# Another split of one elementwise product between VectorE and GpSimd in a selective-scan kernel

## What was changed

In the second slot of each chunk but the first (m % 4 == 1, 17 slots of 72), VectorE makes the drive of three channel blocks and GpSimd that of one; all other slots stay at two and two. The scan that waits for GpSimd's drive is then the fourth of that slot, not the third.

```diff
+        def on_vector(m):
+            return 3 if m >= NQ and m % NQ == 1 else 2
+
...
-                nc.vector.tensor_tensor(DB[m % 2][:, 0:2, :], DUREP[k % 2][:, 0:2, :],
-                                        BQ[:, 0, :].unsqueeze(1).to_broadcast([P, 2, T]), ALU.mult).then_inc(s_db, 1)
+                n = on_vector(m)
+                nc.vector.tensor_tensor(DB[m % 2][:, 0:n, :], DUREP[k % 2][:, 0:n, :],
+                                        BQ[:, 0, :].unsqueeze(1).to_broadcast([P, n, T]), ALU.mult).then_inc(s_db, 1)
...
-                if r == 2:
+                if r == on_vector(m):
                     dve.wait_ge(s_dbp, m + 1)
...
-                nc.gpsimd.tensor_tensor(DB[m % 2][:, 2:4, :], DUREP[k % 2][:, 2:4, :],
-                                        BS[m % 2][:].unsqueeze(1).to_broadcast([P, 2, T]), ALU.mult).then_inc(s_dbp, 1)
+                n = on_vector(m)
+                nc.gpsimd.tensor_tensor(DB[m % 2][:, n:4, :], DUREP[k % 2][:, n:4, :],
+                                        BS[m % 2][:].unsqueeze(1).to_broadcast([P, 4 - n, T]), ALU.mult).then_inc(s_dbp, 1)
```

## The program it belongs to

```python
def step(h, inputs):
    dt_t, B_t, C_t, u_t = inputs
    dA = jnp.exp(dt_t[:, :, None] * A)
    h = dA * h + (dt_t * u_t)[:, :, None] * B_t[:, None, :]
    y = jnp.einsum('bdn,bn->bd', h, C_t)
    return (h, y)
```

## Where the time went without the edit

| | |
|---|---|
| median of 3 runs | 577.17 us (576.94 to 584.11) |
| the profiled execution's own time | 581.63 us |
| its span in the trace | 579.8 us |
| VectorE (DVE) busy | 510.9 us, 88% |
| GpSimd (POOL) busy | 491.5 us, 85% |
| TensorE (PE) busy | 435.9 us, 75% |
| ScalarE (ACT) busy | 431.0 us, 74% |

### Its profile

How to read it: one execution, slowest core, us unless ns; L and a number is a source line. 1 busy time by engine, 2 the same in 40 slices (tenths; PEclk the granted TensorE clock), 3 DMA queues, 4 the chain that set the end, 5 groups by cost and what they waited for, 6 DMA issues and landing times.

```text
span 579.8 us, 6224 instructions
## 1 busy us (share of the span) xinstructions
PE 435.9 (75%) x1612; PEld 180.1 (31%) x1612; DVE 510.9 (88%) x545; ACT 431.0 (74%) x696; POOL 491.5 (85%) x148
## 2 busy tenths in 40 slices
PE   5737687868786479586888787787868795867695
PEld 3513142423332214142333232323323241322242
DVE  3449899989999999898999999999999999989443
ACT  2646969778788396969888888888788979866410
POOL 0039999999999599999999999999999999999600
PEclk9878797979889698898999799979998999979699
DMA  6199492937475619192939494857566675931100
GB/s 221 54 242 250 115 218 66 210 101 156 109 147 132 133 39 214 53 216 71 221 111 212 115 206 106 197 133 169 147 155 155 150 174 127 209 106 50 36 27 37
DMA packets 36810, 81.02 MB, mean 140 GB/s; under 512 B 5216, under 2 KB 7152, under 8 KB 34600
## 3 DMA queue, kind: packets, MB, share of 16 engines
q1 hardware_dynamic: 36632, 80.28, 57.7%
q10 hardware_dynamic: 144, 0.36, 0.2%
HBM read 68.22 MB, written 12.40 MB: 139 GB/s over the span
## 4 chain that ended last, share of the span: by engine, by line
PE 22%; DVE 15%; POOL 15%; ACT 11%; issue 10%; DVEq 0%; ACTq 0%; POOLq 0%
POOL PR L1184 13%; DVE HS L1008 10%; PE YP L551 4%; ACT DA L753 3%; POOL DB L1197 3%; DVE DB L990 2%; PE WPZ L464 2%; PE BQ L522 2%; ACT L879 2%; PE WPU L483 2%; ACT L873 2%; PE WPD L447 2%; PE WPU L436 2%; PE DA L649 1%; DVE XT L1046 1%
## 5 line engine op out<-in xcount | busy, mean ns | idle before, releaser
L1184 POOL TENSOR_TENSOR PR<-HS,CREP 128x2048 f32<-128x2048 f32 x72 | 326.1, 4530 | 18.9 <-DVE HS L1008 18.6
L1008 DVE TENSOR_TENSOR_SCAN HS<-DA,CARRY,DB 128x512 f32<-128x512 f32 (+1 forms) x256 | 298.6, 1201 | 10.6 <-ACT DA L753 10.6
L753 ACT ACTIVATE DA<-DTREP,AN 128x512 f32<-128x512 f32 x288 | 195.3, 686 | 76.6 <-DVE HS L1008 74.1
L1197 POOL TENSOR_TENSOR DB<-DUREP,BS 128x1024 f32<-128x1024 f32 x72 | 170.7, 2371 | 36.6 <-DMA DUREP<-scr_du 35.4
L522 PE MATMUL BQ<-U,WB 128*128 128x512 f32 x144 | 88.4, 699 | 64.6 <-DVE DB L990 62.7
L551 PE MATMUL YP<-PR,PB 128*32 128x512 f32 x576 | 90.0, 679 | 33.0 <-POOL PR L1184 32.9
L990 DVE TENSOR_TENSOR DB<-DUREP,BQ 128x1024 f32<-128x1024 f32 x72 | 86.1, 1196 | 4.9 <-DMA DUREP<-scr_du 3.0
L1008 DVE TENSOR_TENSOR_SCAN HS<-DA,HINIT,DB 128x512 f32<-128x512 f32 (+1 forms) x64 | 62.6, 996 | 5.5 <-ACT DA L753 5.5
L522 PEld LDWEIGHTS BQ<-U,WB 128*128 128x128 f32 x144 | 25.7, 204 | 99.8 <-DVE DB L990 91.9
L741 ACT ACTIVATE BS<-BQ 128x512 f32<-128x512 f32 x72 | 42.0, 583 | 4.3 <-PE BQ L522 4.3
L483 PE MATMUL WPU<-XN,WU 128*128 128x256 f32 (+1 forms) x190 | 41.9, 370 | 2.7 <-DVE XN L918 2.7
(11 more groups left out here) (145 smaller groups left out, 471.6 us busy)
## 6 DMA issues: line engine op xcount, KB each, us to landing
DUREP<-scr_du SPq DMA_DIRECT2D x68, 256.0 KB, 4.6
DTREP<-scr_dt SPq DMA_DIRECT2D x68, 256.0 KB, 7.5
CREP<-scr_c SPq DMA_DIRECT2D x68, 256.0 KB, 10.5
scr_du<-DU SPq DMA_DIRECT2D x18, 256.0 KB, 2.0
scr_dt<-DTS SPq DMA_DIRECT2D x18, 256.0 KB, 2.0
GU<-in_gate_up SPq DMA_DIRECT2D x8, 512.0 KB, 10.2
X<-in_x SPq DMA_DIRECT2D x4, 576.0 KB, 6.3
DN<-in_down SPq DMA_DIRECT2D x8, 256.0 KB, 8.0
```

The lines of the kernel that those rows point to most:

```text
L753: nc.scalar.activation(DA[:, n % RING_A, :], DTREP[k % 2][:, r, :], ACT.Exp, scale=AN[:, 4 * q + r:4 * q + r + 1]).then_inc(s_da, 1)
L1008: ins = nc.vector.tensor_tensor_scan(H[m % 2][:, r, cols], DA[:, n % RING_A, cols], DB[m % 2][:, r, cols], start[:, at:at + 1], ALU.mult, ...
L1184: nc.gpsimd.tensor_tensor(PR[m % 2][:], H[m % 2][:], CREP[k % 2][:, q, :].unsqueeze(1).to_broadcast([P, NR, T]), ALU.mult).then_inc(s_prod, 1)
L1197: nc.gpsimd.tensor_tensor(DB[m % 2][:, 2:4, :], DUREP[k % 2][:, 2:4, :], BS[m % 2][:].unsqueeze(1).to_broadcast([P, 2, T]), ALU.mult).then ...
```

## Measured

Run time went up by 0.78%.

The changed kernel took 583.63 us (median), the kernel before, timed beside it, 578.60 us: a ratio of 1.0078, with a 95% interval of 1.0054 to 1.0101. The change makes the kernel slower by 0.8%, by this ratio some 4.5 us. The profiled execution of the changed kernel took 586.05 us, its span is 584.2 us.

A forecast was written before the change was run, and what follows sets the result against it. The prediction took GpSimd and VectorE, both nearly full in the eighteen chunks, to bound the kernel. A loss of 1 to 4 us in late chunks and a gain of 1 to 3 us in early ones summed to about zero: 577 us, range 569 to 585.

The forecast's parts named there:

- GpSimd's saving turns into a wait for the scan of slot 0: Next chunk's slot 0 product: GpSimd is free about 1.18 us earlier, but the scan it needs ends at about 384.06.
- This product starts 0.1 us later, or 0.56 us where an expert's result is added in slot 0: Slot 0 product behind the shorter drive: 0.1 us later, not 1.2 us earlier; 0.56 us later where VectorE adds an expert's result.
- VectorE's added time mostly fits into its wait for ScalarE's decay, 1.01 us in slot 3: VectorE in slot 3: the added 0.56 us mostly fits into the 1.01 us wait for ScalarE's decay.
- strongest way to end slower: ScalarE's decays wait for scans and shift with them, so idle time absorbs nothing: 17 times 0.56 us, 587 us; chance 0.07.
- 0.1 to 0.3 us lost in each of some 12 late chunks, 1 to 4 us: Late chunks: products start late behind the scan of slot 0, 0.1 to 0.3 us in each of some 12, 1 to 4 us.
- 1 to 3 us gained in four early chunks, where GpSimd is full and VectorE has room: Four early chunks: GpSimd full, VectorE with more room, 0.3 to 0.8 us gained in each, 1 to 3 us.

## Afterwards

### Why the prediction was wrong

The prediction was no change (577 us), as the sum of a small loss in late chunks and a like gain in early ones; the kernel became slower by a ratio of 1.0078 (1.0054 to 1.0101), 583.63 for 578.60 us.

The main cause: the change adds 0.53 us to one drive on VectorE in each of 17 chunks (1.73 us for 1.20), and VectorE's work is on the path that sets the time. With VectorE's longer drive alone, and GpSimd's as it was, the ratio was 1.0088 (1.0068 to 1.0107), the whole loss. What the change takes from GpSimd in turn, 1.1 us a chunk, buys nothing there: with GpSimd's shorter drive alone the ratio was 0.9989 (0.9968 to 1.0009).

Point by point:

- *GpSimd's saving turns into a wait for the scan of slot 0.* Right. The product behind the shorter drive needs that scan, which ended 0.44 us ahead of it before. GpSimd's idle time ahead of its products grew from 18.9 to 40.6 us, while its drives took 18.7 us less.
- *This product starts 0.1 us later, or 0.56 us where an expert's result is added in slot 0.* Right in kind; the smaller of the two was put at half its size: the way to it from the product before became longer by 0.22 us in a chunk without the addition (6.79 to 7.01 us) and by 0.53 us in one with it (7.14 to 7.67 us).
- *VectorE's added time mostly fits into its wait for ScalarE's decay, 1.01 us in slot 3.* Wrong, and the first step that failed. Over the whole kernel VectorE waited 16.1 us for decays before and 16.0 us after, with 9.0 us more work in its drives. That wait is no room for this work: ScalarE makes each decay after the scan that frees its buffer, three scans back. In the chunk with the wait of 1.01 us, a decay waited for such a scan until 393.82; from there ScalarE was at work until the decay for which VectorE's scan waited, and that scan began at 401.81, 7.99 us later. After the change the two times are 395.77 and 403.52, 7.75 us apart. The longer drive stands ahead of the scan that releases ScalarE, so it delays both engines. Work put between that scan and the wait was not tried. The prediction had named this as its strongest way to end slower, with the whole 0.56 us a chunk and 587 us. About half of that came. Part of the rest was taken up by other waits of VectorE: at the gate, where it waits for TensorE's sum over a chunk's products, the time fell from 2.9 to 1.6 us, and for projections of TensorE ahead of an expert's addition from 2.2 to 1.5 us.
- *0.1 to 0.3 us lost in each of some 12 late chunks, 1 to 4 us.* The sum came out at its upper end, but the loss of one chunk was put too small: the products slipped by 3.95 us from chunk 8 to chunk 17, 0.44 us in each of nine chunks, and 3.61 us of it arose between a product of slot 3 and the next of slot 0. These nine chunks hold 4.8 us of VectorE's added work, so most of it came through; the eight chunks before them hold 4.2 us, and at their end the products were 0.21 us late. That the sum still fits, with fewer chunks that lose more each, is luck. Starts from single executions are uncertain by some 2 us: with the change in chunks 1 to 5 alone, where all later instructions are those of the kernel before, the slip still rose by 1.8 us from chunk 8 to chunk 9 and was gone again by chunk 17. With VectorE's longer drive alone the products slipped by 3.67 us from chunk 8 to chunk 17.
- *1 to 3 us gained in four early chunks, where GpSimd is full and VectorE has room.* Wrong, the second step that failed, and the one that made the sum zero. With the change in chunks 1 to 5 alone the ratio was 1.0011 (0.9988 to 1.0033). GpSimd was full there, but from the product of slot 3 to that of the following slot 1 it took 13.63, 13.92, 13.62 and 13.62 us in chunks 2 to 5 before, and 13.91, 13.92, 14.34 and 13.64 us after, with the shorter drive inside. In that stretch VectorE waits at the gate for TensorE's sum over the last products, and then runs slot 1's scans, for which GpSimd waits. The sum went with TensorE's granted clock: in chunks 2 to 4 of the changed kernel the clock during the sum was 0.50 (1.2 GHz), the sum took 1.93 or 1.94 us, and VectorE passed the gate 6.63 or 6.64 us after the product of slot 3 had begun. Before the change that was so in chunk 3 alone of these; in chunk 2 the sum took 1.06 us at 0.97. With GpSimd's shorter drive alone, the stretch was 13.03 and 13.10 us in the two chunks where the sum ran at 1.00 (2.4 GHz), and 13.92 and 14.35 us in the two at 0.50. So about 0.5 us a chunk could be gained early, but not where the sum was slow; and in chunk 5 of the changed kernel, with the sum at 1.00, VectorE reached the gate without a wait, later by its own longer work. Whether the change brought the lower clock into chunks 2 and 4, or whether that varies between executions, one trace of each kernel does not show. That the gate sets the early pace is read from these stretches; moving it behind the first scan and drive made them 13.61, 14.05 and 14.46 us in chunks 2 to 4, so no run shows it by itself.

A first idea for a remedy also fell. VectorE's longer drive cost no less in the fourth slot, behind which GpSimd's product has its scans 1.4 us early (396.14 for 397.54 before the change): 1.0103 (1.0067 to 1.0140) alone. But GpSimd's shorter drive is worth something there: with both the ratio was 1.0024 (1.0002 to 1.0046). So VectorE's added work cost about the same in both places, and GpSimd's saving counted only where the product behind it was not waiting for scans already.

Slower instructions by contention between the two engines played no part: GpSimd's product took 4530 ns before and 4528 ns after, each of the 72 between 4.50 and 4.59 us, and its drive of two blocks 2371 and 2370 ns. The Trainium skill (SBUF — State Buffer, section "Who interferes with whom") says that a VectorE instruction with at most one input in SBUF, outside its two-port modes, does not contend with GpSimd. The scans here read the decays, and the drives the projected B, from PSUM, and the trace agrees with its unchanged times. The Trainium skill (Perfetto Trace Analysis, section "Optimizing Scalar/DVE Operations") warns that moving work between these two engines might not help, because of their shared port. Here it did not help, but by the waits that the rows show, and not by a slower instruction.

TensorE's clock does not explain the loss either. Its mean over an execution was lower with the change (0.897 for 0.902 of full speed), but at like means, 0.897 to 0.900, nine executions of the kernel before, from those beside the experiments, took 576.9 to 582.0 us (median 579.3) and eight of the changed one 583.0 to 585.3 us (median 583.6).

### What to carry to other kernels

When two engines are both nearly full and wait for each other in turn, an engine's busy share (GpSimd 85%, VectorE 88% here) does not say which one a chunk is paced by; take each engine's part of a trade alone, and two runs answer it: here 1.0088 with VectorE's part, 0.9989 with GpSimd's. Time saved on an engine counts only if the instruction behind it is not about to wait for something else; look at how far ahead its inputs are (0.44 us here, against 1.1 us saved). And an idle gap takes up added work only if its releaser does not itself wait for that work: the gap behind a ring of buffers here moved along with it (16.1 us in all before, 16.0 us after).

### What the runs showed of the hardware

One block more costs VectorE 0.53 us and saves GpSimd 1.09 us (1.73 for 1.20 us, 1.28 for 2.37 us), so of the two engines VectorE made this product about twice as fast per block. GpSimd's products (4530 and 4528 ns) and VectorE's scans of 512 columns (1268 and 1267 ns) took as long after the split as before. TensorE's sum over one slot's products took 1.06 us where the granted clock was 1.00, and 1.93 us where it was 0.50.
